# A Mamba and mixture-of-experts layer on eight cores: the first two conv blocks in fp32 from unscaled weights, and a new order of the middle

## The chip, the cores and the metric

One Trainium2 chip, eight NeuronCores in two dies (cores 0 to 3 and 4 to 7). The program is the same on every core, and no core waits for another. The metric is the device time of one execution, in microseconds (us), of the slowest core. Engines: TensorE (PE in the rows, PEld its weight loads), VectorE (DVE), ScalarE (ACT), GpSimd (POOL) and SyncE (SP), which issues all transfers.

## The reference

The input is 4 sequences of 1024 tokens of 256 features. For each token a layer norm, then two branches whose results are added to the input:

```python
x = L0_attn_hidden_states
xn = _layernorm(x, axis=-1)
x = x + _L0_attn_ref(xn, ...) + _L0_ffn_ref(xn, ...)

# in _L0_attn_ref (a Mamba-2 layer: 32 heads of 64, 8 groups, state 32)
zxbcdt = (hidden_states @ W_in + b_in) * mup_vector
...
xBC = silu(conv(xBC) + conv_b)            # 4 taps along the tokens
dt = softplus(dt + dt_bias)
a = exp(dt * -exp(A_log))
db = dt[..., None, None] * x[..., None] * Bh[:, :, :, None, :]
states = associative_scan(combine, (a, db), axis=1)
y = (states . Ch + D_param * x) * silu(z)
y = (grouped rms norm of y) * norm_w
return y @ W_out + b_out

# in _L0_ffn_ref: a shared expert (704) with a sigmoid gate, and 8 experts (176), the best 2 of a softmax
return shared_out + sparse_out
```

## The kernel before

**Tiling.** Each core has 512 tokens of its own and the 512 preceding tokens of the same sequence (zeros for the first half of a sequence). Of the preceding tokens only what the state at their end needs is computed: 18 conv blocks (of 128 channels) with their taps, and from them one state. Channels stand on the 128 partitions and tokens along the free side, so a block of a projection is a 128x512 product into one PSUM bank.

**Numbers.** A projection is computed from fp16 parts. The weights of one matrix are scaled by a power of two, cut into a high fp16 part (ScalarE, `split_high`, L1018, passes at L1023, L1025 and L1027) and a low fp16 part (VectorE's `split_low`, L1449, or GpSimd's, L1269), and three products high x high, high x low and low x high are added (`pairs`, L609 to L612; six matmuls a block, `project`). The scale comes from the largest diagonal entry of the weights' gram matrix: gram on TensorE (`gram`, L651), diagonal on VectorE (`norms`, L1422), spread over the partitions on TensorE (`spread_diagonal`, L668), maximum on VectorE, a power on GpSimd (`largest`, L1263), the rest on VectorE (`scale`, L1432). There are four such matrices: WX (x, B, C), WGU (gate and up of the experts), WDOWN and WZ; each is cut in pieces (four for each). In a split with `for_gpsimd=True` ScalarE scales the piece in place first (a pass more), and GpSimd subtracts; with False ScalarE makes one pass, and VectorE scales and subtracts.

**Stages.** (1) From 0 to about 31 us: norm and turn of the preceding tokens, gram and scale of WX, its split, and the first conv blocks. (2) From there to about 190 us: an order written out by hand, `MAIN` (L106), which every engine walks through and of which each takes the steps that concern it. (3) A scan over 32 steps of 4 chunks and 8 groups, with the gate projection z between. (4) The gates, the norm and the output projection.

**Steps of `MAIN` that matter here.** "feed" p projects the conv blocks 2p and 2p+1 of the preceding tokens on TensorE and copies each out of its bank twice on ScalarE (`conv_input`, L1047: L1052 the shifted input with `ev_scale`, L1053 the last tap with `tap_scale`). "conv" p is the other three taps of that pair on VectorE (L1552, six instructions). "silu", "turn" and "states" follow from these on ScalarE and TensorE. "experts" n is expert block n: a gate and an up projection (L742), ScalarE's silu of the gate (L1137) and, in "inner" n on VectorE, gate times up (L1649) and times the routing weight (L1655). "hidden high" and "hidden low" split the result, "down" n multiplies by the down weights. "gram", "norms", "spread", "largest" and "scale" are the steps above. "high" is a one-pass split, "split" a two-pass one, "low" is the low part on VectorE and "split low" on GpSimd. "route" and "dt" are VectorE's routing and step sizes, "weigh b" is the weighting of B by the decays (L1601), "tokens" the turn of the own tokens, "ends" GpSimd's copy of the last three columns of a block, "after" a wait of GpSimd that only sets its order.

**What holds an engine up.** Each engine takes its steps strictly in this order. Banks go round in rings: `a_bank` has three (feed, turn, gate, own), `d_bank` three or two (gram, spread, small products, up, routing weight), and a product waits until the third-last user of its ring was copied out (`a_slot`, L595; `d_slot`, L601). A feed is copied out only when the conv four blocks earlier is done, because its buffer `u` has four places.

All the transfers of weights are issued at the start (L551 to L563), except the down weights, which wait for the low parts of WX.

## Time and profile before

| | us |
|---|---|
| median of 3 runs (lowest, highest) | 341.38 (339.55, 342.85) |
| profiled execution | 341.13 |
| its span on the slowest core, core 1 | 339.3 |
| spans of the eight cores | 334.1 to 339.3 |

| engine on core 1 | busy us | share of the span |
|---|---|---|
| TensorE, matmuls | 302.3 | 89% |
| TensorE, weight loads | 194.0 | 57% |
| VectorE | 255.7 | 75% |
| ScalarE | 200.7 | 59% |
| GpSimd | 102.8 | 30% |

The profiled execution is 0.25 us shorter than the median, and 1.83 us of it lie around the span. A share of the span is a mean over stages with different limits, so the stages are read apart. The granted clock is a share of TensorE's 2.4 GHz: 0.50 is its other level of 1.2 GHz.

### The profile page before, as it was taken

Reading aid. Unit: us, or ns where it says so; the run is one execution under the profiler, and the core shown is the slowest. Engines: PE = TensorE matmul, PEld = TensorE weight load, DVE = VectorE, ACT = ScalarE, POOL = GpSimd, SP = SyncE. Lnnn points to the kernel's source line nnn. Section 1 sums busy time; section 2 is a strip of 40 time slices with the busy share of each in tenths; the row PEclk is TensorE's granted clock in tenths of the full one; section 3 lists DMA queues with packets and bytes.
Section 4 is the critical chain, followed back from the end, with each engine's and each line's share of the span. In section 5 each row is a group of like instructions: output and inputs, shape, how many; then the busy total and the mean of one; then the engine's idle time right before and its main releaser. Section 6 shows DMA issues by size and latency. Waiting matters only on the chain.

```text
span 339.3 us, 6306 instructions; the slowest of 8 cores (334.1 to 339.3 us)
## 1 busy us (share of the span) xinstructions
PE 302.3 (89%) x2423; PEld 194.0 (57%) x2423; DVE 255.7 (75%) x479; ACT 200.7 (59%) x375; POOL 102.8 (30%) x109
## 2 busy tenths in 40 slices
PE   0748987489899999999999899997979999999996
PEld 0715744126455555444444459996957887456884
DVE  3069798987997677889998848879999554964443
ACT  1268073468989989785957355377562577961000
POOL 2130210232523464173314153235532130630300
PEclk9969897959999999989989999999997999998989
DMA  7998400000000000010000282138001010000001
GB/s 205 314 338 270 190 2 0 0 0 3 0 2 1 2 3 1 17 47 0 2 1 0 54 238 85 32 56 257 18 15 33 3 33 0 2 1 0 2 0 62
DMA packets 8157, 19.41 MB, mean 57 GB/s; under 512 B 1024, under 2 KB 5728, under 8 KB 7232
## 3 DMA queue, kind: packets, MB, share of 16 engines
...
## 4 chain that ended last, share of the span: by engine, by line
PE 69%; DVE 15%; DMA 7%; issue 3%; ACT 3%; SPq 2%; POOL 1%; DVEq 0%; ACTq 0%; POOLq 0%
PE bank L610 11%; PE bank L611 10%; PE bank L612 10%; PE bank L994 9%; DMA xbc<-w_gu 7%; PE bank L854 4%; PE bank L843 4%; PE bank L660 3%; DVE late L1552 2%; PE bank L698 2%; PE bank L815 2%; PE bank L797 2%; DVE gu_l L1809 2%; PE bank L805 2%; PE bank L806 2%
## 5 line engine op out<-in xcount | busy, mean ns | idle before, releaser
L1552 DVE SCALAR_TENSOR_TENSOR arena<-arena,parm 128x512 f32<-128x512 f32 x45 | 34.8, 819 | 5.1 <-ACT arena L1053 4.3
L1052 ACT ACTIVATE arena<-bank,ev_bias,ev_scale 128x512 f32<-128x512 f32 x29 | 22.8, 786 | 21.8 <-PE bank L612 14.4
L610 PE MATMUL bank<-xh,gu_h 128*128 128x512 f16 (+1 forms) x68 | 27.5, 405 | 5.1 <-DVE arena L1649 5.0
L1194 ACT ACTIVATE late<-bank,da 128x128 f32<-128x128 f32 x64 | 17.6, 379 | 23.1 <-PE bank L806 23.1
L1552 DVE SCALAR_TENSOR_TENSOR late<-arena,parm,late 128x512 f32<-128x512 f32 x42 | 30.2, 767 | 1.0 <-ACT late L1053 1.0
L994 PE MATMUL bank<-gu_l,xbc 128*128 128x256 f32 x128 | 30.8, 404 | 0.0
L994 PEld LDWEIGHTS bank<-gu_l,xbc 128*128 128x128 f32 x128 | 25.8, 203 | 4.9 <-issue 0.8
L611 PE MATMUL bank<-xl,gu_h 128*128 128x512 f16 (+1 forms) x68 | 27.7, 407 | 0.0
L612 PE MATMUL bank<-xh,gu_l 128*128 128x512 f16 (+1 forms) x68 | 27.7, 407 | 0.0
L1751 DVE SCALAR_TENSOR_TENSOR xbc<-xbc,parm,bank 128x128 f32<-128x128 f32 x64 | 19.2, 341 | 9.9 <-PE bank L854 9.4
L1782 DVE SCALAR_TENSOR_TENSOR wd_l<-bank,gv,wd_l 128x256 f32<-128x256 f32 x32 | 14.0, 480 | 16.2 <-PE bank L994 15.4
L1313 POOL TENSOR_TENSOR arena<-arena 128x512 f16<-128x512 f32 (+1 forms) x9 | 12.3, 1374 | 34.4 <-ACT arena L1116 25.6
L843 PE MATMUL bank<-arena 128*128 128x128 f32 x128 | 19.0, 291 | 3.5 <-DVE arena L1660 2.4
L610 PE MATMUL bank<-late,wx_h 128*128 128x512 f16 (+1 forms) x40 | 16.6, 423 | 5.6 <-DVE wx_l L1452 4.9
L1322 POOL TENSOR_TENSOR arena<-sc,cf 128x1024 f32<-128x1024 f32 x8 | 15.1, 1893 | 20.3 <-DVE sc L1729 15.6
L1552 DVE SCALAR_TENSOR_TENSOR late<-late,parm 128x512 f32<-128x512 f32 x27 | 21.1, 780 | 0.0
L1194 ACT ACTIVATE arena<-bank,da 128x128 f32<-128x128 f32 x64 | 17.7, 385 | 4.1 <-PE bank L806 4.1
L660 PE MATMUL bank<-xbc 128*128 128x128 bf16 (+1 forms) x110 | 10.1, 250 | 11.1 <-DMA xbc<-w_x 9.8
L1649 DVE SCALAR_TENSOR_TENSOR arena<-bank,in_scale,arena 128x512 f32<-128x512 f32 (+1 forms) x17 | 12.7, 745 | 9.4 <-PE bank L612 6.4
L843 PEld LDWEIGHTS bank<-arena 128*128 128x128 f32 x128 | 16.6, 197 | 5.1 <-DVE arena L1660 2.9
L1053 ACT ACTIVATE late<-bank,late 128x512 f32<-128x512 f32 x23 | 18.2, 790 | 0.0
L1137 ACT ACTIVATE arena<-bank,down_s 128x512 f32<-128x512 f32 (+1 forms) x17 | 11.8, 692 | 9.0 <-PE bank L612 8.9
...
## 6 DMA issues: line engine op xcount, KB each, us to landing
...
```

Of the source, the lines that this page charges most:

```text
L610: mm(o, wh, rh, start=start, stop=False)
L611: mm(o, wh, rl, start=False, stop=False)
L612: return mm(o, wl, rh, start=False, stop=stop)
L660: last = mm(b[0:m, 0:m], w, w, start=i == 0 and k == 0, stop=i == PIECES[j] - 1 and k + P >= width, skip_group_check=True)
L843: mm(b[:, span(pr)], sbd[:, g, pr * P:(pr + 1) * P], crep[:, g, :], start=pr == 0, stop=False, skip_group_check=True)
L994: last = mm(b[:, j * D:(j + 1) * D], xbc[:, n, span(2 * k + j)], wo[:, n, :], start=n == 2 * g, stop=n == 2 * g + 1)
L1052: fn(u[n % RU][:, TAPS - 1:UW], b[:, :], ACT.Identity, bias=ev_bias[:, j:j + 1], scale=ev_scale[:, j:j + 1])
L1053: ins = fn(acc[n % RACC], b[:, :], ACT.Identity, bias=tap_bias[:, k:k + 1], scale=tap_scale[:, k:k + 1])
L1194: ins = fn(lb[s % 4][:, span(h)], b[:, span(h)], ACT.Exp, bias=da_own[:, q, 4 * g + h:4 * g + h + 1])
L1322: gp.tensor_tensor(sbd[:, 4 * b:4 * b + 4, :].rearrange("p g (h w) -> p g h w", h=4), sc[:, 4 * b:4 * b + 4, :].unsqueeze(2).broadcast_to( ...
L1552: ins = v.scalar_tensor_tensor(a, uu[:, j:j + TT], w, a, ALU.mult, ALU.add)
L1751: ins = v.scalar_tensor_tensor(xx, xx, d_par[:, 2 * g + k:2 * g + k + 1], b[:, span(k)], ALU.mult, ALU.add)
```

## The change

The conv blocks 0 and 1 of the preceding tokens are no longer projected from the split weights. TensorE multiplies the fp32 weights as they came (`raw_x[0]`) with the fp32 tokens, as soon as its spread for the WX scale is issued, and ScalarE copies the result out with `mup` and a new vector `tap_plain` in place of the scaled ones. VectorE makes `tap_plain` and `tap_bias` while it waits for the spread, and `ev_scale` and `tap_scale` after the first low piece. On ScalarE the two blocks stand behind the high part of x piece 0; the pieces 1 to 3 are now steps of `MAIN` ("x high", "x low").

`MAIN` is written in another order. In its first part: feed 2 stands between the gram of WGU and its spread; silu 0 comes ahead of WGU's scale; the routing comes ahead of the norms of WDOWN; inner 1 and the scale of WDOWN come ahead of conv 2; feed 3 stands between the expert blocks 0 and 1. Other pieces go to GpSimd: before, VectorE made the low parts of WGU 0, 1, 2 and of WDOWN 2, 3, and GpSimd those of WGU 3 and of WDOWN 0, 1; now VectorE makes WGU 0, 1, 3, and GpSimd WGU 2 and WDOWN 0 to 3. Some later steps (turn, states, down, own conv, own silu) change places by one or two. In the scan a few gate blocks come one or two steps earlier, the second split of WZ one step later, and the second addition of the expert result at step 31 in place of 21.

```diff
-LOW_X_ON_DVE = 4
+PLAIN = 2
-Z_GRAM_AT, Z_SCALE_AT, Z_SPLIT_AT = 5, 7, (8, 9, 11, 13)
+Z_GRAM_AT, Z_SCALE_AT, Z_SPLIT_AT = 5, 7, (8, 10, 11, 13)
-TOTAL_AT = {5: 0, 21: 1}
+TOTAL_AT = {5: 0, 31: 1}
-Z_AT = {18: 0, 19: 1, 21: 2, 22: 3, 26: 4, 27: 5, 28: 6, 29: 7}
-GATES_AT = 31
+Z_AT = {18: 0, 19: 1, 20: 2, 22: 3, 24: 4, 25: 5, 26: 6, 29: 7}
+GATES_AT = 30
 MAIN = [
...
-    ("silu", 0), ("inner", 1), ("high", (WGU, 1)), ("hidden high", 0), ("silu", 1), ("high", (WGU, 2)),
+    ("split", (WGU, 2)), ("scale", WDOWN), ("silu", 1), ("spread", WDOWN), ("hidden high", 1), ("experts", 2),
...
@@ ring_a
-    out = [("xn", 0, c) for c in range(KC)]
+    out = [("xn", 0, c) for c in range(KC)] + [("pu", n) for n in range(PLAIN)]
@@ TensorE
+            pe.wait_ge(a_done.sem, a_done.at(("xn", 0, KC - 1)))
+            for n in range(PLAIN):
+                b = a_slot(("pu", n))
+                for c in range(KC):
+                    last = mm(b[:, :], raw_x[0][:, c * CB * P + n * P:c * CB * P + (n + 1) * P], x32[0][:, c, :],
+                              start=c == 0, stop=c == KC - 1)
+                last.then_inc(a_full.sem, 1)
             pairs_ready(0)
@@ ScalarE
-                fn(u[n % RU][:, TAPS - 1:UW], b[:, :], ACT.Identity, bias=ev_bias[:, j:j + 1], scale=ev_scale[:, j:j + 1])
-                ins = fn(acc[n % RACC], b[:, :], ACT.Identity, bias=tap_bias[:, k:k + 1], scale=tap_scale[:, k:k + 1])
+                if item[0] == "pu" and n < PLAIN:
+                    scale, tap = mup[:, j:j + 1], tap_plain[:, n:n + 1]
+                else:
+                    scale, tap = ev_scale[:, j:j + 1], tap_scale[:, k:k + 1]
+                fn(u[n % RU][:, TAPS - 1:UW], b[:, :], ACT.Identity, bias=ev_bias[:, j:j + 1], scale=scale)
+                ins = fn(acc[n % RACC], b[:, :], ACT.Identity, bias=tap_bias[:, k:k + 1], scale=tap)
...
-            for i in range(CHUNKS):
-                split_high(WX, i, i >= LOW_X_ON_DVE)
+            split_high(WX, 0, False)
+            act.wait_ge(s_tap, 1)
+            for n in range(PLAIN):
+                conv_input(("pu", n), PREV_ORDER[n], n)
@@ VectorE
-            scale(WX)
-            link(v.tensor_scalar(ev_scale[:, NX:NIN], mup[:, NX:NIN], down_s[:, WX:WX + 1], None, ALU.mult))
...
-            v.tensor_tensor(tap_scale, ev_scale[:, NX:NIN], last_tap, ALU.mult)
+            first = PREV_ORDER[0]
+            v.tensor_tensor(tap_plain, mup[:, NX + first:NX + first + PLAIN], last_tap[:, first:first + PLAIN], ALU.mult)
...
+            scale(WX)
             split_low(WX, 0, s_lo_x[0])
+            link(v.tensor_scalar(ev_scale[:, NX:NIN], mup[:, NX:NIN], down_s[:, WX:WX + 1], None, ALU.mult))
+            v.tensor_tensor(tap_scale, ev_scale[:, NX:NIN], last_tap, ALU.mult).then_inc(s_tap, 1)
             token_stats(1)
             token_norm(1)
-            for i in range(1, LOW_X_ON_DVE):
-                split_low(WX, i, s_lo_x[i])
```

Where the instructions stand. TensorE at the start of the program, from the last gram of WX (L660) and the spread (L671) on; `late` holds the fp16 tokens, `arena` the fp32 ones, `xbc` the fp32 weights. Before:

```order
L660 MATMUL bank<-xbc 128x128 x20
L671 MATMUL bank<-late,one 128x128
L610 MATMUL bank<-late,wx_h 128x512
L611 MATMUL bank<-late,wx_h 128x512
L612 MATMUL bank<-late,wx_l 128x512
```

Now:

```order
L660 MATMUL bank<-xbc 128x128 x20
L671 MATMUL bank<-late,one 128x128
L885 MATMUL bank<-arena,xbc 128x512 x4
L610 MATMUL bank<-late,wx_h 128x512
L611 MATMUL bank<-late,wx_h 128x512
```

The four fp32 products at L885 are blocks 0 and 1; the fp16 matmuls behind them begin with block 2.

GpSimd from the low part of the own tokens (`xl`) on; `gmax` is the power of a scale (here WDOWN's), the subtraction into `arena` a "hidden low", the one into `gu_l` the low part of WGU piece 2. Before:

```order
L1283 TENSOR_TENSOR xl<-arena,xh 128x512 x2
L1296 COPY hist<-arena 128x3
L1296 COPY hist<-late 128x3
L1313 TENSOR_TENSOR arena<-arena 128x512
L1296 COPY hist<-arena 128x3 x2
L1267 TENSOR_TENSOR gmax<-gmax,half 128x1
```

Now:

```order
L1298 TENSOR_TENSOR xl<-arena,xh 128x512 x2
L1311 COPY hist<-arena 128x3
L1311 COPY hist<-late 128x3
L1287 TENSOR_TENSOR gu_l<-wd_l,gu_h 128x2048
L1282 TENSOR_TENSOR gmax<-gmax,half 128x1
L1328 TENSOR_TENSOR arena<-arena 128x512
```

The power of WDOWN's scale now stands behind the low part of WGU piece 2.

VectorE from the last step of dt (`da`) on; L1552 (now L1567) are the taps of conv 2, L1649 and L1655 (now L1664 and L1670) are inner 1, `gmax` to `out_scale` is WDOWN's scale, `gu_l` are low parts of WGU. Before:

```order
L1539 TENSOR_SCALAR da<-da 128x256
L1552 SCALAR_TENSOR_TENSOR late<-arena,parm,late 128x512 x6
L1649 SCALAR_TENSOR_TENSOR arena<-bank,in_scale,arena 128x512
L1655 TENSOR_TENSOR arena<-arena,bank 128x512
L1439 TENSOR_REDUCE gmax<-bank 128x1
L1441 TENSOR_SCALAR gmax<-gmax 128x1
L1444 TENSOR_SCALAR up_s<-gmax 128x1
L1445 TENSOR_SCALAR up_s<-up_s 128x1
L1446 RECIPROCAL down_s<-up_s 128x1
L1615 TENSOR_SCALAR out_scale<-out_scale,down_s 128x1
L1452 SCALAR_TENSOR_TENSOR gu_l<-wd_l,up_s,gu_h 128x2048
L1452 SCALAR_TENSOR_TENSOR gu_l<-wd_h,up_s,gu_h 128x2048
```

Now:

```order
L1554 TENSOR_SCALAR da<-da 128x256
L1664 SCALAR_TENSOR_TENSOR arena<-bank,in_scale,arena 128x512
L1670 TENSOR_TENSOR arena<-arena,bank 128x512
L1454 TENSOR_REDUCE gmax<-bank 128x1
L1456 TENSOR_SCALAR gmax<-gmax 128x1
L1459 TENSOR_SCALAR up_s<-gmax 128x1
L1460 TENSOR_SCALAR up_s<-up_s 128x1
L1461 RECIPROCAL down_s<-up_s 128x1
L1630 TENSOR_SCALAR out_scale<-out_scale,down_s 128x1
L1567 SCALAR_TENSOR_TENSOR late<-arena,parm,late 128x512 x6
```

Conv 2 went behind inner 1 and the scale, and the low part of piece 2 (`wd_l`) left VectorE.

## Rows read from the trace of the kernel before

**Rows 1.** Stages, core 1: busy PE, PEld, DVE, ACT, POOL (count), clock, DMA share, GB/s

```profile
47.10:90.00 42.90, 33.13 (x159) 15.82 (x163) 38.07 (x75) 26.49 (x34) 10.51 (x12) 0.84 0.00 1
...
122.00:200.00 78.00, 76.78 (x457) 37.02 (x456) 66.29 (x97) 58.38 (x100) 28.71 (x36) 0.95 0.10 26
200.00:339.30 139.30, 130.77 (x1278) 103.00 (x1276) 97.64 (x201) 64.90 (x171) 41.33 (x27) 0.96 0.15 44
```

**Rows 2.** The chain that ended last, core 1, 0 to 125 us: start, length, what

```profile
8.56 23.06 DMA xbc<-w_gu
31.67 3.98 PE bank L660 x66
...
93.12 1.06 PE bank L698 x8
```

**Rows 3.** TensorE, core 1, in order of time: first split block, spread of WGU

```profile
22.08 0.59 PE L610 MATMUL bank<-late,wx_h 128*128 128x512 f16 x1 [4.93 <-DVE wx_l L1452]
...
36.02 0.49 PE L671 MATMUL bank<-late,one 128*128 128x128 f32 x2 [0.39 <-DVE late L1428]
```

**Rows 4.** TensorE, core 1, from 300 us: fp32 products of the output projection

```profile
302.90 3.46 PE L994 MATMUL bank<-gu_l,xbc 128*128 128x256 f32 x15
```

**Rows 5.** TensorE, core 7: start of the gram of WGU, and its spread

```profile
33.55 1.89 PE L660 MATMUL bank<-xbc 128*128 128x128 bf16 x16 [2.45 <-DMA xbc<-w_gu]
39.26 0.49 PE L671 MATMUL bank<-late,one 128*128 128x128 f32 x2 [0.38 <-DVE late L1428]
```

**Rows 6.** Busy time, core 7, the first 3 us of that gram; columns as in rows 1

```profile
33.50:36.50 3.00, 2.95 (x28) 2.96 (x29) 2.56 (x4) 0.17 (x1) 0.00 (x0) 0.50 0.88 262
```

**Rows 7.** VectorE, core 1, in order of time, idle time before in brackets

```profile
35.67 0.29 DVE L1428 TENSOR_TENSOR late<-bank,cf 128x128 f32<-128x128 f32 x1 [0.92 <-PE bank L660]
...
63.27 4.06 DVE L1552 SCALAR_TENSOR_TENSOR late<-arena,parm,late 128x512 f32<-128x512 f32 x6
67.25 0.74 DVE L1649 SCALAR_TENSOR_TENSOR arena<-bank,in_scale,arena 128x512 f32<-128x512 f32 x1
...
68.70 0.28 DVE L1439 TENSOR_REDUCE gmax<-bank 128x1 f32<-128x128 f32 x1
...
69.84 0.15 DVE L1444 TENSOR_SCALAR up_s<-gmax 128x1 uint32<-128x1 uint32 x1 [0.67 <-POOL gmax L1267]
...
70.67 2.35 DVE L1452 SCALAR_TENSOR_TENSOR gu_l<-wd_l,up_s,gu_h 128x2048 f16<-128x2048 f32 x1
...
83.06 0.75 DVE L1649 SCALAR_TENSOR_TENSOR arena<-bank,in_scale,arena 128x512 f32<-128x512 f32 x1 [2.02 <-PE bank L612]
...
84.84 4.87 DVE L1601 TENSOR_TENSOR arena<-bank,w_end 128x512 f32<-128x512 f32 x8
```

**Rows 8.** TensorE, core 1: routing weight of expert block 0; up projection of block 2

```profile
53.15 0.39 PE L763 MATMUL bank<-cmbb,cb 96*128 96x512 bf16 x1 [0.85 <-DVE cmbb L1467]
...
68.05 0.61 PE L610 MATMUL bank<-xh,gu_h 128*128 128x512 f16 x1 [5.03 <-DVE arena L1649]
```

**Rows 9.** ScalarE, core 1: the two passes of a split, WGU piece 3

```profile
110.68 2.28 ACT L1023 ACTIVATE xbc<-xbc,up_s 128x2304 f32<-128x2304 f32 x1
112.99 2.12 ACT L1025 ACTIVATE gu_h<-xbc 128x2304 f16<-128x2304 f32 x1
```

**Rows 10.** GpSimd, core 1: low parts of a down piece and of WGU piece 3

```profile
82.37 2.25 POOL L1272 TENSOR_TENSOR wd_l<-xbc,wd_h 128x1088 f16<-128x1088 f32 x1 [5.81 <-ACT wd_h L1025]
...
115.19 4.94 POOL L1272 TENSOR_TENSOR gu_l<-xbc,gu_h 128x2304 f16<-128x2304 f32 x1 [5.48 <-ACT gu_h L1025]
```

**Rows 11.** Busy time, core 1, two stretches; columns as in rows 1

```profile
53.00:57.00 4.00, 3.85 (x10) 1.43 (x11) 3.38 (x7) 1.01 (x2) 0.00 (x0) 0.57 0.00 0
...
100.00:120.00 20.00, 19.48 (x167) 10.01 (x164) 12.72 (x19) 19.82 (x29) 8.07 (x7) 1.00 0.01 1
```

**Rows 12.** VectorE, core 1: one tap of conv 5 (L1552)

```profile
96.33 1.65 DVE L1552 SCALAR_TENSOR_TENSOR late<-late,parm 128x512 f32<-128x512 f32 x1
```

**Rows 13.** GpSimd, core 1: the subtraction beside it

```profile
95.83 1.60 POOL L1313 TENSOR_TENSOR late<-arena,late 128x512 f16<-128x512 f32 x1 [4.14 <-DVE arena L1655]
```

78 lines of the change are left out of this document (41 added, 37 removed).

## The prediction

> **What bounds the kernel now.** I read the stages of the core first, then the chain that ended last, then TensorE's waits, and last the queue of each engine around them. In the stage table [rows 1] TensorE is busy 76.78 of 78.00 us from 122 to 200 us: there it is the bound. It is not from 47.1 to 90 us, where it is busy 33.13 of 42.90 us, at a mean clock of 0.84, while VectorE is busy 38.07. The chain [rows 2] says what holds the first 90 us. It begins with the transfer of the gate and up weights, 23.06 us long from its issue, which lets TensorE start at 31.67 us; then comes the gram over these weights (66 matmuls, 3.98 us), and from there mostly VectorE's serial work: the routing, the step sizes dt, conv 2, inner 1, the scale of the down weights with GpSimd's power between, and the weighting of B, whose end at 89.7 us releases the first state product. So a change in the first 90 us is worth what it takes out of that VectorE chain, and no more; from there on TensorE must have stayed fed.
>
> **The change part by part.**
>
> *The two plain blocks.* TensorE waits 4.93 us for the first split of the x weights [rows 3]. The change fills this with 4 fp32 products of 128x512. In the trace 15 fp32 instructions of 256 columns take 3.46 us [rows 4], 0.23 each; a product is two of them, so one of 512 columns is about 0.92 and four are 3.7 us (7.4 at 1.2 GHz). They replace 12 fp16 matmuls of 512 columns, which at 2.4 GHz take 512/2400 = 0.213 us each, 2.6 us. Either way they are done by 25 us, and nothing on TensorE can pass 31.67 us, because the gram waits for the transfer. The removed wait of 4.93 us is therefore worth 0: what is late next is the same transfer. ScalarE copies the two plain blocks out before it splits x pieces 1 to 3, and VectorE makes two small scale vectors after the first low piece instead of ahead of it. That moves conv 0 later by some 0.75 us, and VectorE's wait of 0.92 us for the gram's result [rows 7] covers it. Bounds: 0 and +0.4.
>
> *The clock at the gram.* This is the price of the part before. TensorE now has only blocks 2 and 3 and the turn of the own tokens between 22 and 31.67 us, some 4 us of work. ScalarE, from 19 us on, passes four x pieces of 1280 columns (1.2 us each by 2.12 for 2304 [rows 9]) and copies the two plain blocks out (1.4 each), so it comes to block 2 at about 27 us; the second half of the turn needs that bank and ends near 28.7. TensorE thus idles some 2.5 us before the turn and 3 us after it. In the trace of before core 1 idles little there and goes from the gram's start to the spread in 36.02 - 31.67 = 4.35 us [rows 2, 3]. Core 7 idled 2.45 us first, and it shows a granted clock of 0.50 (1.2 GHz) in the 3 us after; it needs 39.26 - 33.55 = 5.71 us [rows 5, 6]: 1.36 more. As the idle time is now longer, I charge +1.4. Bounds: 0 (the clock stays up) and +2.0 (all 66 matmuls of 3.98 us at half rate would be +4.0, but on core 7 the low clock lasted 3 us, not to the end). The gram's delay lies on VectorE's chain in full, since conv 0 ends before it and conv 1, the scale and the small products are queued behind it. Block pair 2, now between gram and spread, costs nothing: its 2.6 us and the spread are over before VectorE has done conv 1 (4.06 us) and asks for it. The small products, now behind both, end just as VectorE comes to them, up to 0.3 us late, which the bound of +2.0 holds. The routing ahead of the norms of WDOWN swaps two steps ahead of the same product: 0.
>
> *Inner 1 ahead of conv 2, and the gate/up piece 2 on GpSimd.* Before, inner 1 stood behind conv 2 (six taps, 4.06 us), and TensorE waited 5.03 us for the bank that inner 1 frees [rows 7, 8]. Now inner 1 follows dt at once, at 63.3 instead of 67.25 us, so that wait shrinks by 4 us. But the step behind it is the down scale, and in it VectorE waits for GpSimd's power, 0.67 us before [rows 7]. GpSimd now has the low half of piece 2 (2048 columns) queued ahead of that power. Its one row of this kind is 4.94 us for 2304 columns, so 4.4 us; from the two others (2.25 for 1088) it would be 4.2 [rows 10]. When does it start? TensorE gets past the first expert block at 53.15 us [rows 8]; then 12 matmuls of block pair 3 and 6 of gate 1 follow. The clock there is 0.57 in the mean [rows 11]; with nine at 0.43 and nine at 0.21 us gate 1 stands at 59.2. ScalarE takes half a us to catch up and 0.6 for gate 1, then one pass for piece 1 and two for piece 2. Two passes of 2304 columns took 2.28 and 2.12 us [rows 9], so at 2048 columns three passes are 1.9 + 2.0 + 1.9 = 5.8. Piece 2 is ready at 66.0, its low half at 70.4, the power at 71.0. VectorE has been waiting since 65.2: inner 1 and the first half of the scale took from 67.25 to 69.84 - 0.67 = 69.17 before, 1.9 us, and start at 63.3 now. So the wait is 5.8 us instead of 0.67, and the scale, 0.83 us from there, ends at 71.8 us, against 70.67 before.
>
> From there to the end of the weighting of B VectorE has before: two low pieces of 2.3, inner 2 with 1.45 (as inner 1, 67.25 to 68.70), conv 3 with 4.0, the tail 0.4, a wait of 2.02 for TensorE, and 6.65 for inner 3 and the weighting (83.06 to 84.84 + 4.87 = 89.71): 19.1 us [rows 7]. After: conv 2 with 4.0, inner 2, one low piece, conv 3, tail, inner 3, weighting: 18.8 us and no wait, as TensorE is ahead: 71.8 + 18.8 = 90.6. The term is +0.9. If the clock is not low from 53 us on, gate 1 comes 1.9 us earlier: -1.0. These are its bounds.
>
> *Behind the weighting.* TensorE then has the token turn of pair 2 behind it already; eight transposes of 1.06 us [rows 2] go: -1.1. Bounds: -1.1 and 0.
>
> *ScalarE's extra passes.* Three pieces now get a second pass (2.0 and twice some 1.1) and one loses it (2.28); two table loads more fall into its idle time before 47 us. Between 100 and 120 us ScalarE is busy 19.82 of 20.00 us [rows 11], so what is added near there counts. I see two waits that are new: the turn of pair 5 behind a state product, and silu 7 right behind conv 7, some 2 us in all, of which TensorE's queue covers half. I take +0.9; bounds 0 and +2.4.
>
> *The last part.* In the scan the diff moves some gate blocks one or two steps forward, one split one step back, and one addition from step 21 to 31. From 200 us on TensorE lacks 139.30 - 130.77 = 8.53 us [rows 1]; VectorE's norm scaling and sum over the state set most of that, and these stay. I take -0.3; bounds -1.0 and +1.0.
>
> *Sum.* 0 + 1.4 + 0.9 - 1.1 + 0.9 - 0.3 = +1.8 us. The profiled execution took 341.13 us (span 339.3 and 1.83 around it), 0.25 under the median of the runs, 341.38. So 342.9 us. From the bounds: 341.13 - 3.1 = 338.0 and 341.13 + 6.7 = 347.8; with each term off by half of its bounds at most, 340 to 345.
>
> **A rule weighed.** GpSimd gains 4.4 + 2 x 2.25 us of low pieces and gives up 4.94. In the trace one conv tap took 1.65 us while a GpSimd subtraction of 1.60 us ran from 95.83 [rows 12, 13]; six taps undisturbed take 4.06 [rows 7], so some 0.9 us was lost. Down piece 2 now starts on GpSimd behind inner 5, just where VectorE begins conv 5, and down piece 3 beside the own-token taps. The sum has 0 for this, as I count some 4 us of idle VectorE behind conv 5, where it waits for the gate of block 6. The Trainium skill (SBUF — State Buffer, "Who interferes with whom") has a rule that speaks against the change: a VectorE instruction with two SBUF inputs and a GpSimd instruction that reads SBUF exclude each other, whoever came first holding the port to its end. The row agrees with it; if it acted on the path at both places, the sum would be that of the rival below, 344.7 instead of 342.9.
>
> **The rivals.**
> - *Faster: the power is not late.* If gate 1 and the split of piece 2 come early enough, VectorE's wait stays near 0.67 us and the scale ends at 66.7 instead of 71.8; the 5.03 us wait is then really gone. For it: TensorE's wait is the longest of the trace [rows 8]. Against it: six ScalarE and GpSimd steps in a row would have to start 5 us earlier than the first expert block lets them. Time: 342.9 - 5.1 = 337.8.
> - *Slower: TensorE falls back to 1.2 GHz between 71 and 90 us.* ScalarE's queue holds the gate of expert block 2 behind the down scale, and that of block 3 behind a split which waits for VectorE's low piece at about 80; I count TensorE waits of 2.2, 1.2 and 3.3 us there. If two of them each leave 3 to 4 us at the low clock, TensorE loses some 3.4 us; what it has in hand over the weighting of B is under 1 us, so +2.7. It decides once block pair 5 starts later than 86 us. Time: 345.6.
> - *Slower by GpSimd.* Both down pieces hold up VectorE's taps, each by the 0.9 us of the row, and on the path: +1.8, 344.7 us. (At most it is the whole 2.25 us each, if the tap comes just behind the start: +4.5.)
> - *Nothing of it reaches the path:* the gram keeps its clock and all else cancels, 341.1; I count this with the forecast.
>
> **How the numbers follow.** The forecast (342.9, little change) gets 0.52, the late power not late 0.18, the low clock 0.20, GpSimd's hold 0.10. A measurement here tells a change of about 1% from none: 338.0 to 344.8 us. The forecast stays within it, and GpSimd's rival just does; so 0.62 same, 0.18 faster, 0.20 slower. The range reaches to the faster rival with half a us beyond it and to the slow one with 1 us: 337.2 to 346.5.
>
> **What would show it.** Right: the gram starts when the transfer lands, as before; several cores show the low clock in it; VectorE has a wait of 4 to 6 us for GpSimd's power near 66 to 71 us, and the wait of 5.03 us on TensorE is down to 2; the first state product starts 0 to 3 us later than 89.7. Wrong: a gram that starts earlier, a power that VectorE hardly waits for, or a gain or loss that arises behind 122 us, where I see nothing.

## The result, and the profile after

The changed kernel takes 347.06 us (median of 4 runs, 346.02 to 348.6), the kernel before beside it 340.47: ratio 1.020, 95% interval 1.0164 to 1.0235. The forecast was 342.9 us with a range of 337.2 to 346.5; the time lies above it. The profiled execution took 347.63 us, with a span of 345.8 us on the slowest core, core 0.

Where the time went is read from milestones, each counted from the start of the gram of WGU on its core, and each the median of the eight cores (in brackets the difference of before and after). The "first combine" is TensorE's first product with the routing weights (L763 in [rows 8]).

| from, to | before | after | |
|---|---|---|---|
| first instruction to the gram's start | 31.69 | 32.36 | (+0.67) |
| gram's start to the first combine on TensorE | 21.40 | 23.32 | (+1.92) |
| first combine to the end of WDOWN's scale | 17.55 | 16.88 | (-0.67) |
| WDOWN's scale to the end of the weighting of B | 18.78 | 22.64 | (+3.86) |
| weighting of B to own block 0 on TensorE | 31.69 | 32.12 | (+0.43) |
| own block 0 to the first step of the scan | 81.14 | 81.57 | (+0.43) |
| first step of the scan to TensorE's last product | 130.95 | 131.47 | (+0.52) |

So most of the loss arises ahead of the first state product, in two pieces: 1.9 us at the gram, and 3.9 us between the scale and the weighting. The small differences of the first row and the last two lie within what single executions scatter: the five runs below that keep the changed kernel's start (e1, e1b, e2, e3, e11) begin the gram at 31.44 to 32.02 us, and e4, whose last part is that of before, has 80.39 and 128.95 us in the last two rows. The stages of core 0 of the changed kernel, columns as in [rows 1], from its first up projection to the end of the weighting, and the two stretches that answer to the last two of [rows 1]:

```profile
50.27:95.67 45.40, 33.32 (x151) 16.05 (x151) 38.25 (x71) 28.95 (x36) 15.96 (x11) 0.88 0.00 1
129.49:208.00 78.51, 74.50 (x459) 35.80 (x459) 70.04 (x97) 58.09 (x99) 34.76 (x39) 1.00 0.09 25
208.00:345.80 137.80, 129.84 (x1276) 102.78 (x1274) 96.71 (x201) 64.65 (x169) 42.84 (x27) 0.97 0.14 45
```

The first stretch is 2.5 us longer than before, with TensorE and VectorE about as busy as they were; GpSimd went from 10.51 to 15.96 us and ScalarE from 26.49 to 28.95. The two late stretches have hardly changed in length. (Ratios leave out disturbed executions, at most half of a kernel's, and as e13's profiled one was disturbed on four cores, its milestones are the median of the other four.)

*At the gram.* TensorE on core 0, start of the gram, and where a wait of 5.03 us stood before [rows 5, 8]; then busy time in the first 3 us of the gram, which answers to [rows 6]:

```profile
32.34 1.89 PE L660 MATMUL bank<-xbc 128*128 128x128 bf16 x16 [3.22 <-DMA xbc<-w_gu]
...
66.21 0.39 PE L610 MATMUL bank<-xh,gu_h 128*128 128x512 f16 x1 [2.77 <-DVE arena L1664]
```

```profile
32.30:35.30 3.00, 2.96 (x28) 2.97 (x29) 3.00 (x5) 0.00 (x0) 0.00 (x0) 0.50 1.02 335
```

TensorE idles 3.22 us ahead of the gram and the granted clock in it is 0.50; it is 0.50 to 0.56 on all eight cores, where before two of the eight were at 0.50 and 0.51 and six at 1.00. The wait of 5.03 us (6.84 or 6.85 on five of the eight cores of before) is 2.77 us on all eight; the forecast had it down to 2.

*Between scale and weighting.* VectorE on core 0 in order of time (L1567 is a tap, L1616 the weighting; answers to [rows 7]), and GpSimd beside it (answers to [rows 10, 13]):

```profile
65.41 0.74 DVE L1664 SCALAR_TENSOR_TENSOR arena<-bank,in_scale,arena 128x512 f32<-128x512 f32 x1
...
72.25 0.15 DVE L1459 TENSOR_SCALAR up_s<-gmax 128x1 uint32<-128x1 uint32 x1 [4.91 <-POOL gmax L1282]
...
73.07 5.02 DVE L1567 SCALAR_TENSOR_TENSOR late<-arena,parm,late 128x512 f32<-128x512 f32 x6
...
83.71 0.75 DVE L1567 SCALAR_TENSOR_TENSOR late<-late,parm 128x512 f32<-128x512 f32 x1
84.37 2.73 DVE L1567 SCALAR_TENSOR_TENSOR late<-arena,parm,late 128x512 f32<-128x512 f32 x1
87.03 1.64 DVE L1567 SCALAR_TENSOR_TENSOR late<-late,parm 128x512 f32<-128x512 f32 x1
...
90.79 4.88 DVE L1616 TENSOR_TENSOR arena<-bank,w_end 128x512 f32<-128x512 f32 x8
```

```profile
67.64 4.06 POOL L1287 TENSOR_TENSOR gu_l<-wd_l,gu_h 128x2048 f16<-128x2048 f32 x1 [20.72 <-ACT gu_h L1032]
71.66 0.55 POOL L1282 TENSOR_TENSOR gmax<-gmax,half 128x1 f32<-128x1 f32 x1
72.17 1.16 POOL L1328 TENSOR_TENSOR arena<-arena 128x512 f16<-128x512 f32 x1
73.28 1.97 POOL L1311 COPY hist<-arena 128x3 f32<-128x3 f32 x3
...
75.87 1.67 POOL L1328 TENSOR_TENSOR arena<-arena 128x512 f16<-128x512 f32 x1
84.31 2.25 POOL L1287 TENSOR_TENSOR wd_l<-xbc,wd_h 128x1088 f16<-128x1088 f32 x1 [6.77 <-ACT wd_h L1032]
86.52 1.59 POOL L1328 TENSOR_TENSOR late<-arena,late 128x512 f16<-128x512 f32 x1
91.53 2.25 POOL L1287 TENSOR_TENSOR wd_l<-xbc,wd_h 128x1088 f16<-128x1088 f32 x1 [3.41 <-ACT wd_h L1032]
```

The reader is to see three things. VectorE waits 4.91 us for the power, which stands behind the subtraction for WGU's piece 2 on GpSimd. Conv 2 takes 5.02 us for its six taps instead of 4.06. In conv 3 a tap that starts 0.06 us after a subtraction takes 2.73 us and ends 0.54 us behind it; the next meets the second subtraction (86.52 to 88.11) and ends 0.56 us behind that one. Conv 3 takes 6.9 us instead of 4.06. The weighting, with one operand in PSUM, takes 4.88 us beside a like subtraction from 91.53, as before [rows 7].

TensorE waits 2.22 and 3.59 us in this stretch, the second time up to 84.96, and its clock is low behind that; busy time of core 0, columns as in [rows 1]:

```profile
84.00:88.00 4.00, 3.04 (x8) 1.15 (x9) 4.00 (x3) 3.07 (x5) 3.69 (x2) 0.57 0.02 4
```

*Ahead of the scale* something went the other way, and the sum of the prediction has no term for it. In the kernel before, GpSimd's hidden block 0 already held up VectorE's step sizes (dt), which lie on the path. One step of dt and the subtraction beside it, core 1 of before; then the same step, core 0 of the changed kernel:

```profile
60.52 1.27 DVE L1535 SCALAR_TENSOR_TENSOR late<-late 128x256 f32<-128x256 f32 x1
```

```profile
60.21 1.30 POOL L1313 TENSOR_TENSOR arena<-arena 128x512 f16<-128x512 f32 x1 [16.36 <-ACT arena L1116]
```

```profile
63.50 0.42 DVE L1550 SCALAR_TENSOR_TENSOR late<-late 128x256 f32<-128x256 f32 x1
```

All of dt took 9.18 to 9.31 us on the eight cores of before and takes 8.32 or 8.33 now, as the new order moves hidden block 0 behind the power. So the change took one such hold of 0.85 to 0.99 us off the path, and put larger ones on it.

### The profile page after: what moved, and what is told of

It reads as the page before. It is cut to its first block, busy times and chain, and to the rows that moved or that the text cites. A ratio compares the mean times of both kernels' runs of the same rounds, so it can differ in the third digit from the quotient of the medians.

```text
span 345.8 us, 6297 instructions; the slowest of 8 cores (339.6 to 345.8 us)
## 1 busy us (share of the span) xinstructions
PE 299.9 (87%) x2419; PEld 193.9 (56%) x2419; DVE 259.2 (75%) x478; ACT 206.5 (60%) x379; POOL 113.7 (33%) x111
## 4 chain that ended last, share of the span: by engine, by line
PE 34%; DVE 21%; issue 5%; ACT 4%; DVEq 0%; POOL 0%; ACTq 0%; POOLq 0%
PE bank L1001 9%; DVE late L1567 8%; PE bank L843 4%; DVE arena L1567 4%; PE bank L854 4%; PE bank L610 3%; PE bank L612 2%; PE bank L611 2%; PE bank L815 2%; DVE gu_l L1826 2%; PE bank L797 2%; DVE arena L1664 1%; PE bank L805 1%; PE bank L806 1%; PE bank L984 1%
## 5 line engine op out<-in xcount | busy, mean ns | idle before, releaser
L1567 DVE SCALAR_TENSOR_TENSOR late<-arena,parm,late 128x512 f32<-128x512 f32 x42 | 36.7, 921 | 1.2 <-ACT late L1064 1.2
L1567 DVE SCALAR_TENSOR_TENSOR arena<-arena,parm 128x512 f32<-128x512 f32 x45 | 34.6, 816 | 0.4 <-issue 0.4
L1063 ACT ACTIVATE arena<-bank,ev_bias,ev_scale 128x512 f32<-128x512 f32 x27 | 21.2, 784 | 15.1 <-PE bank L612 13.4
L611 PE MATMUL bank<-xl,gu_h 128*128 128x512 f16 (+1 forms) x68 | 27.0, 397 | 0.0
L612 PE MATMUL bank<-xh,gu_l 128*128 128x512 f16 (+1 forms) x68 | 26.8, 394 | 0.0
L1567 DVE SCALAR_TENSOR_TENSOR late<-late,parm 128x512 f32<-128x512 f32 x27 | 22.8, 844 | 0.0
L660 PE MATMUL bank<-xbc 128*128 128x128 bf16 (+1 forms) x110 | 10.6, 261 | 13.6 <-DMA xbc<-w_x 10.4
L1664 DVE SCALAR_TENSOR_TENSOR arena<-bank,in_scale,arena 128x512 f32<-128x512 f32 (+1 forms) x17 | 12.7, 746 | 11.2 <-PE bank L612 7.5
L1388 POOL TENSOR_TENSOR arena<-arena 128x512 f32<-128x512 f32 x8 | 11.8, 1475 | 23.6 <-ACT arena L1197 20.6
L610 PE MATMUL bank<-late,wx_h 128*128 128x512 f16 (+1 forms) x36 | 13.7, 390 | 5.8 <-ACT arena L1150 4.1
```

What stands on the lines that cost most here:

```text
L610: mm(o, wh, rh, start=start, stop=False)
L611: mm(o, wh, rl, start=False, stop=False)
L612: return mm(o, wl, rh, start=False, stop=stop)
L1063: fn(u[n % RU][:, TAPS - 1:UW], b[:, :], ACT.Identity, bias=ev_bias[:, j:j + 1], scale=scale)
L1567: ins = v.scalar_tensor_tensor(a, uu[:, j:j + TT], w, a, ALU.mult, ALU.add)
L1664: v.scalar_tensor_tensor(h, b[0:m, :], in_scale[0:m, 0:1], gact[n % 2][0:m, :], ALU.mult, ALU.mult).then_inc(d_done.sem, 1)
```

## The experiments

Three theories of the loss: *cold gram* (the low clock, 1.9 us), *late power* (4.2 us more wait, against the 4.0 us of conv 2 that went behind the scale), *shared access* (a VectorE instruction with two operands in SBUF and a GpSimd subtraction hold each other up, conv 2 and 3, 3.9 us). In the rows `bank` is in PSUM, and `arena`, `late` and `parm` are in SBUF. The rivals: the loss sits in the start or in the last part, or it is TensorE's and ScalarE's queues that set own block 0. The table has all runs; each ratio is to runs of the kernel before taken beside that run, and is of the slowest core, while the milestones are medians of one execution, so that the two need not agree to a microsecond. Milestones as above, from the gram's start (the scale of before, e4 and e6 has conv 2 in front of it, that of the others behind it). The diffs below show only the steps that move.

| kernel | ratio to before (95%) | gram | combine | scale | weighting ends | own 0 |
|---|---|---|---|---|---|---|
| before | 1 | 31.69 | +21.40 | +38.95 | +57.73 | +89.42 |
| after | 1.020 (1.0164 to 1.0235) | 32.36 | +23.32 | +40.20 | +62.84 | +94.96 |
| e4_plain_alone | 1.0047 (1.0024 to 1.0070) | 31.67 | +23.70 | +41.30 | +59.28 | +91.03 |
| e5_order_alone | 1.0177 (1.0143 to 1.0210) | 31.61 | +21.93 | +39.15 | +61.79 | +93.96 |
| e6_tables_alone | 0.9981 (0.9963 to 1.0000) | 31.56 | +21.41 | +38.95 | +57.95 | +89.74 |
| e1_conv3_alone | 1.0248 (1.0209 to 1.0287) | 31.83 | +23.82 | +40.70 | +64.39 | +97.80 |
| e1b_conv3_alone | 1.0105 (1.0056 to 1.0154) | 31.44 | +23.73 | +40.60 | +60.75 | +92.06 |
| e2_power_first | 1.0161 (1.0105 to 1.0218) | 31.71 | +23.45 | +36.11 | +61.67 | +94.35 |
| e3_wgu2_on_vector | 1.0102 (1.0072 to 1.0132) | 32.02 | +23.97 | +36.61 | +61.51 | +93.14 |
| e7_feed2_ahead | 1.0222 (1.0160 to 1.0283) | 33.56 | +21.69 | +38.56 | +61.21 | +92.81 |
| e10_warm_in_time | 1.0178 (1.0151 to 1.0205) | 32.62 | +21.67 | +38.56 | +61.20 | +93.98 |
| e8_all_three | 1.0042 (1.0010 to 1.0075) | 34.07 | +21.89 | +34.55 | +56.94 | +88.49 |
| e9_four | 1.0007 (0.9979 to 1.0035) | 32.14 | +21.67 | +34.32 | +57.22 | +88.80 |
| e9b_no_plain | 0.9989 (0.9963 to 1.0016) | 31.81 | +21.92 | +34.57 | +57.46 | +89.05 |
| e11_block1_waits | 1.0170 (1.0139 to 1.0201) | 31.64 | +23.90 | +40.77 | +62.52 | +95.17 |
| e12_warm_conv3 | 1.0036 (1.0006 to 1.0065) | 32.49 | +21.95 | +39.44 | +59.57 | +90.68 |
| e13_no_plain_block1 | 0.9971 (0.9941 to 1.0000) | 31.51 | +22.16 | +34.80 | +56.31 | +87.52 |

**e4_plain_alone** and **e5_order_alone** cut the change in two. In e4 the list of after begins, and the list and tables of before follow; in e5 no block is plain.

```diff
 MAIN = [
+    ("x low", 1), ("x high", 1), ("x high", 2), ("x high", 3), ("x low", 2), ("x low", 3),
-    ("after", ("conv", 1)), ("ends", 0), ("feed", 0), ("conv", 0), ("feed", 1),
+    ("after", ("conv", 1)), ("ends", 0), ("conv", 0), ("feed", 1),
...
```

```diff
-PLAIN = 2
+PLAIN = 0
...
-    ("x low", 1), ("x high", 1), ("x high", 2), ("x high", 3), ("feed", 1), ("x low", 2), ("x low", 3), ("ends", 0),
+    ("x low", 1), ("x high", 1), ("x high", 2), ("x high", 3), ("x low", 2), ("x low", 3), ("feed", 0), ("feed", 1),
+    ("ends", 0),
```

> The kernel before with the two plain blocks alone (their matmuls ahead of the x pieces' scale, their bias and tap parts), all else in the order and with the tables of before. Cold gram: the plain blocks are done before the transfer of the expert weights lets the gram begin, TensorE has idled ahead of it and its matmuls run at the low clock; the first combine ends about 1.9 us later after the gram's start than before, and the end comes 1.9 us later, ratio 1.003 to 1.008. Order: the loss sits in the middle list and not in the start; ratio 0.998 to 1.002, and own block 0 starts at +89 to +90 us from the gram, as before. Under both the tap chain of blocks 4 to 7 (conv 2, conv 3) stays at 4.0 to 4.1 us each.

> The changed kernel with no plain block: blocks 0 and 1 go from the split x pieces as before, and the middle list, the x pieces in it and the later tables are those of the changed kernel. Order (late power and GpSimd's subtractions beside taps): own block 0 starts at least 4 us later from the gram than before (+93 to +95), conv 3 takes 6 to 7 us, and the time is 1.012 to 1.018 of before. Cold gram alone: TensorE is fed up to the gram, the clock there is the full one, and the time is within 0.5% of before.

The start alone costs 0.47% (1.6 us) and brings the late combine (+23.70), with conv 2 and 3 at 4.06 us; the order without the plain blocks costs 1.77% (6.0 us), with conv 3 at 6.9 us. The order carries most of the loss; the start carries the cold gram.

**e6_tables_alone.**

```diff
-Z_GRAM_AT, Z_SCALE_AT, Z_SPLIT_AT = 5, 7, (8, 9, 11, 13)
+Z_GRAM_AT, Z_SCALE_AT, Z_SPLIT_AT = 5, 7, (8, 10, 11, 13)
...
-TOTAL_AT = {5: 0, 21: 1}
+TOTAL_AT = {5: 0, 31: 1}
...
-Z_AT = {18: 0, 19: 1, 21: 2, 22: 3, 26: 4, 27: 5, 28: 6, 29: 7}
-GATES_AT = 31
+Z_AT = {18: 0, 19: 1, 20: 2, 22: 3, 24: 4, 25: 5, 26: 6, 29: 7}
+GATES_AT = 30
```

> The kernel before with the four tables of the last part (steps of the z pieces, of the totals, of the z blocks and the gates) as changed, all else as before. My sum has -0.3 us for it: ratio 0.997 to 1.001, everything up to the scan as before. Rival (the tables cost part of what the order seems to cost): ratio 1.004 or more.

-0.2% (-0.6 us): the last part is not where the loss is.

**e1_conv3_alone**, then **e1b_conv3_alone**: GpSimd's subtraction is kept off conv 3.

```diff
-    ("hidden low", 1), ("split low", (WDOWN, 0)), ("silu", 2),
+    ("silu", 2),
...
-    ("hidden low", 2),
+    ("after", ("conv", 3)), ("split low", (WDOWN, 0)), ("hidden low", 1), ("hidden low", 2),
```

> The changed kernel, GpSimd's subtraction of WDOWN's piece 0 and of hidden block 1 put behind a wait for conv 3. Shared access of VectorE and GpSimd: conv 3 falls from 6.9 us to 4.0 to 4.4, the weighting of B ends 2.4 to 2.9 us earlier from the gram (+60.5 instead of +63.3), own block 0 and the end come 2 to 2.9 us earlier than in the changed kernel, ratio to before about 1.011 to 1.014. Rival (conv 3 is long because it waits for TensorE's or ScalarE's data): conv 3 stays at 6 to 7 us and the ratio at 1.018 to 1.022. Second rival (the subtraction is needed at once): conv 3 is short, but TensorE waits for the delayed subtractions and the end moves by less than 1 us.

Conv 3 took 4.06 us on all eight cores, and yet the time did not fall: the ratio of 1.0248 is, if anything, above the changed kernel's, and own block 0 came 2.8 us later. VectorE of core 0 in that run:

```profile
87.29 0.75 DVE L1664 SCALAR_TENSOR_TENSOR arena<-bank,in_scale,arena 128x512 f32<-128x512 f32 x1 [3.25 <-POOL arena L1328]
...
88.75 1.88 DVE L1610 TENSOR_TENSOR w_end<-w_end,dt 128x128 f32<-128x128 f32 x1
```

Inner 3 waits 3.25 us for the buffer of hidden block 1, whose low part was delayed too, and the product of w_end and dt (0.28 us in the changed kernel) takes 1.88 beside the subtractions that were moved there. So the run shows the mechanism, and says nothing of its price; e1b leaves hidden block 1 where it was.

```diff
-    ("hidden low", 1), ("split low", (WDOWN, 0)),
+    ("hidden low", 1), ("after", ("conv", 3)), ("split low", (WDOWN, 0)),
```

> The changed kernel with one wait more: GpSimd's subtraction of WDOWN's piece 0 waits for conv 3; hidden block 1 keeps its place ahead of it (in e1_conv3_alone its delay became a wait of VectorE's inner 3). Shared access: conv 3 falls from 6.9 us to 4.0 to 4.3, the subtraction of 2.25 us then stands beside VectorE's reads of PSUM (tail, inner 3), which the traces so far show unchanged beside it; the weighting of B ends 2 to 2.9 us earlier from the gram, own block 0 starts at +92 to +93, ratio to before 1.010 to 1.015. Rival (TensorE's and ScalarE's queues set own block 0): conv 3 is short, own block 0 stays at +94.3 to +95.5 and the ratio at 1.017 to 1.023. It can also come back as in e1: the product of w_end and dt, two operands in SBUF, waits up to 2.2 us for GpSimd.

VectorE of core 0 around the place, and GpSimd beside it:

```profile
83.50 0.74 DVE L1567 SCALAR_TENSOR_TENSOR late<-arena,parm,late 128x512 f32<-128x512 f32 x1
84.17 0.74 DVE L1567 SCALAR_TENSOR_TENSOR late<-late,parm 128x512 f32<-128x512 f32 x1
...
85.26 0.75 DVE L1664 SCALAR_TENSOR_TENSOR arena<-bank,in_scale,arena 128x512 f32<-128x512 f32 x1
86.11 0.69 DVE L1670 TENSOR_TENSOR arena<-arena,bank 128x512 f32<-128x512 f32 x1
86.72 0.67 DVE L1610 TENSOR_TENSOR w_end<-w_end,dt 128x128 f32<-128x128 f32 x1
```

```profile
84.99 2.25 POOL L1287 TENSOR_TENSOR wd_l<-xbc,wd_h 128x1088 f16<-128x1088 f32 x1 [8.32 <-DVE late L1567]
```

One wait on GpSimd, and the ratio falls to 1.0105: the taps take 0.74 us again, the two steps of inner 3, which read PSUM, keep 0.75 and 0.69 beside the same 2.25 us, and the weighting ends 2.1 us earlier. (The taps give 2.9; 0.4 goes to a combine that is as much later in this run, and 0.4 to the product of w_end and dt.) Own block 0 gains 2.9, 0.8 more than the weighting. With that goes TensorE's clock behind the weighting: columns as above, cores 0 and 1 of the changed kernel, then core 0 of e1b.

```profile
95.00:105.00 10.00, 9.23 (x81) 3.92 (x85) 7.73 (x13) 7.94 (x12) 1.16 (x1) 0.67 0.00 0
...
95.00:105.00 10.00, 10.00 (x108) 5.24 (x109) 9.36 (x13) 9.94 (x15) 2.65 (x3) 1.00 0.01 2
```

```profile
95.00:105.00 10.00, 10.00 (x93) 5.13 (x83) 9.90 (x15) 9.94 (x14) 3.60 (x6) 1.00 0.01 2
```

In the changed kernel five cores are at 0.67 to 0.87 there and start own block 0 at +94.95 to +97.15; the three at 1.00 start it at +93.54 to +93.62. In e1b all eight are at 1.00 and at +91.7 to +92.3. Ahead of it TensorE waits in the changed kernel; core 0:

```profile
92.93 0.63 PE L698 MATMUL bank<-cf,late 128*128 128x128 f32 x4 [0.99 <-ACT arena L1064]
...
94.27 0.69 PE L698 MATMUL bank<-cf,late 128*128 128x128 f32 x4 [0.71 <-ACT late L1064]
95.77 0.58 PE L610 MATMUL bank<-arena,wd_h 128*128 128x512 f16 x1 [0.80 <-issue]
```

In e1b no core waits more than 0.18 us from 88 to 100 us. Which of the cores lose the clock does not follow from the weighting alone: in e7 below, cores 0 and 2 end it at +61.20 and +61.19 and are at 0.91 and 1.00 from 95 to 105 us. What decides it there stays open.

**e2_power_first** moves the power ahead of the subtraction for WGU's piece 2, and with that the subtraction onto conv 2.

```diff
-    ("split low", (WGU, 2)), ("low", (WGU, 1)), ("largest", WDOWN),
+    ("largest", WDOWN), ("split low", (WGU, 2)), ("low", (WGU, 1)),
```

> The changed kernel, GpSimd's power for WDOWN put ahead of its subtraction for WGU's piece 2. Late power: the wait falls from 4.9 us to 0.7 and WDOWN's scale ends 4.2 us earlier. Shared access then predicts that the subtraction (4.06 us) stands beside conv 2, whose six taps grow from 5.0 us to 7.5 to 9.2; the weighting of B ends only 0 to 1.7 us earlier, ratio 1.013 to 1.021. Without shared access conv 2 stays at 5.0 us or below, the weighting ends 4 us earlier, ratio 1.006 to 1.010.

VectorE, core 0, and the subtraction on GpSimd:

```profile
66.36 0.15 DVE L1459 TENSOR_SCALAR up_s<-gmax 128x1 uint32<-128x1 uint32 x1 [0.67 <-POOL gmax L1282]
...
67.18 7.93 DVE L1567 SCALAR_TENSOR_TENSOR late<-arena,parm,late 128x512 f32<-128x512 f32 x6
```

```profile
66.28 4.07 POOL L1287 TENSOR_TENSOR gu_l<-wd_l,gu_h 128x2048 f16<-128x2048 f32 x1
```

The wait falls by 4.2 us and conv 2 grows from 5.02 to 7.93: 1.2 of the 4.2 us remain at the weighting, and the ratio of 1.0161 is not clear of the changed kernel's. Late power and shared access are one debt: GpSimd's 4 us are paid as a wait or as stretched taps.

**e3_wgu2_on_vector** takes the piece off GpSimd.

```diff
-    ("split", (WGU, 2)), ("scale", WDOWN),
+    ("high", (WGU, 2)), ("scale", WDOWN),
...
-    ("split low", (WGU, 2)), ("low", (WGU, 1)),
+    ("low", (WGU, 2)), ("low", (WGU, 1)),
```

> The changed kernel, piece 2 of WGU split as in before: ScalarE in one pass, the low part by VectorE (2.35 us) instead of GpSimd (4.06 us). Late power: VectorE's wait for GpSimd's power falls from 4.9 us to 0.5 to 1.5, WDOWN's scale ends about 4 us earlier from the gram, the added low part takes 2.35 back, and the weighting of B ends 1.5 to 2.5 us earlier; ratio to before 1.012 to 1.016. Rival (the wait is covered, other work of VectorE is late anyhow): the 2.35 us come on top, ratio 1.024 to 1.028. Shared access: with GpSimd some 4 us earlier its later subtractions (hidden low 0 and 1, WDOWN's piece 0) fall on conv 2 instead of conv 3, so one of the two convs stays above 5 us.

The wait is 0.67 us, the scale 3.6 us earlier, and VectorE pays 2.35 for the piece: 1.3 us earlier at the weighting, 1.8 at own block 0, ratio 1.0102, somewhat better than expected. Conv 3 stays at 6.95.

**e7_feed2_ahead** and **e10_warm_in_time** fill TensorE's idle time ahead of the gram; e10 has both edits, e7 the second alone.

```diff
-    ("x low", 1), ("x high", 1), ("x high", 2), ("x high", 3), ("feed", 1),
+    ("x low", 1), ("x high", 1), ("feed", 1), ("x high", 2), ("x high", 3),
...
-    ("tokens", 1), ("gram", WGU), ("norms", WGU), ("feed", 2),
+    ("tokens", 1), ("feed", 2), ("gram", WGU), ("norms", WGU),
```

> The changed kernel, feed 2 put ahead of the gram of WGU, in TensorE's idle time before the transfer. Cold gram: TensorE works to within 1 us of the gram, the clock in the gram is 1.00 instead of 0.50, the spread comes 4.4 us behind the gram's start as before, the first combine at +21.2 to +21.9 instead of +23.3, and the time falls by 1.4 to 2.2 us, ratio 1.013 to 1.017. Rival (the start is covered by the later wait for the power): the first combine comes earlier, own block 0 and the time don't (within 0.5 us; ratio 1.018 to 1.022).

> The changed kernel, feed 2 ahead of the gram of WGU as in e7_feed2_ahead, and ScalarE's high parts of x pieces 2 and 3 behind feed 1, so that feed 1 frees its banks 2.6 us earlier and feed 2 ends before the transfer does. Cold gram as a loss of its own: the gram starts at 31.3 to 32.4 us as in the changed kernel, the spread comes 4.4 us behind it, the first combine at +21.7 instead of +23.3, the time falls by 1.2 to 2 us, ratio 1.013 to 1.017. Rival (the start is not on the path that ends last, or the clock only falls elsewhere): ratio 1.018 to 1.023.

In e7 the gram is warm, but feed 2 waits for a bank and ends after the transfer: the gram starts 1.2 us later, and the time does not fall. In e10 it starts at 32.62 us, 0.3 us later than in the changed kernel and 0.6 or more later than in the other five runs with the changed kernel's start. TensorE on core 0 of e10, idle time in brackets, and the clock in the gram:

```profile
30.60 0.38 PE L610 MATMUL bank<-late,wx_h 128*128 128x512 f16 x1 [1.27 <-ACT arena L1045]
...
31.90 1.08 PE L660 MATMUL bank<-xbc 128*128 128x128 bf16 x16
```

```profile
32.00:35.00 3.00, 3.00 (x56) 3.00 (x53) 3.00 (x5) 0.37 (x1) 0.00 (x0) 1.00 0.90 290
```

The combine and the weighting come 1.65 us earlier from the gram, but own block 0 only 1.0, and the ratio of 1.0178 lies between the two expectations (its interval reaches into both), so this run does not decide between them. Behind the weighting five of the eight cores are still at a clock of 0.81 to 0.88 from 95 to 105 us. So the same start was run with conv 3 free:

**e12_warm_conv3** has the edits of e1b and of e10.

> e1b_conv3_alone with the start of e10_warm_in_time: the gram is warm and conv 3 free, only the late power and conv 2 stay. If the cold gram's 1.65 us reach the end where nothing hides them: own block 0 at +90.2 to +90.8 (+92.06 in e1b), ratio 1.004 to 1.008. If they are covered behind the weighting: own block 0 at +91.3 or later and the ratio as in e1b, 1.009 to 1.012.

Ratio 1.0036, where e1b has 1.0105 (the intervals just meet); own block 0 at +90.68 instead of +92.06, and all eight cores at 1.00 from 95 to 105 us. So what the cold gram costs reaches own block 0, and the end, where nothing behind it eats the gain.

**e8_all_three** (e7, e3 and e1b together) and **e9_four** (the same with e10's start, and a wait for conv 2 ahead of GpSimd's hidden block 0), and **e9b_no_plain** (e9's list behind e5's start, feed 2 behind the gram).

```diff
-    ("largest", WDOWN), ("hidden low", 0),
+    ("largest", WDOWN), ("after", ("conv", 2)), ("hidden low", 0),
```

> The changed kernel with the three edits together: feed 2 ahead of the gram (cold gram), WGU's piece 2 back on VectorE (late power), GpSimd's subtraction of WDOWN's piece 0 behind conv 3 (shared access). If the three causes add up: about 2 + 3.5 + 2.5 us come back, own block 0 starts at +88 to +90.5, ratio to before 0.994 to 1.002. If one hides behind another: own block 0 at +91 to +93, ratio 1.004 to 1.010.

> e8_all_three, with ScalarE's high parts of x pieces 2 and 3 behind feed 1 (the gram then starts at 31.5 to 32.5 instead of 34.1 us) and GpSimd's hidden block 0 and the following copies behind a wait for conv 2 (conv 2 then takes 4.0 to 4.2 instead of 5.0 us). If start and shared access cost what the traces show, 1.5 to 2 and 0.9 us come back on e8's 1.0042: ratio 0.995 to 0.999. If the end is set by something else by now: 1.001 to 1.005, with own block 0 no earlier than +88.

> The middle list of e9_four with no plain block: blocks 0 and 1 go from the split x pieces, feed 0 and feed 1 keep TensorE at work up to the gram, feed 2 stands behind it as in the changed kernel. If the two plain blocks gain nothing by themselves (0 in my sum, -0.8 to +1.6 by the runs so far): ratio within 0.3% of e9_four's. If they gain what they take off VectorE's and TensorE's path ahead of the gram: 0.4 to 0.8% slower than e9_four.

With the three causes gone the weighting ends at +56.9, ahead of before, and own block 0 starts at +88.5, as the sum says; the ratio is 1.0042, above the 0.994 to 1.002 expected, since the gram starts 2.4 us later than in before. With the start in time (e9) it is 1.0007: no difference to before that its interval shows. There the wait for conv 2 gained nothing. VectorE, core 0 of e9:

```profile
67.03 4.07 DVE L1567 SCALAR_TENSOR_TENSOR late<-arena,parm,late 128x512 f32<-128x512 f32 x6
72.46 0.75 DVE L1664 SCALAR_TENSOR_TENSOR arena<-bank,in_scale,arena 128x512 f32<-128x512 f32 x1 [1.36 <-POOL arena L1328]
```

Conv 2 is at 4.07 us and inner 2 waits 1.36 for the hidden block that was held back; so 0.995 to 0.999 was too much to expect. With the other start, without the plain blocks (e9b), the time is the same within the intervals, 0.9989.

**e11_block1_waits** and **e13_no_plain_block1** hold back hidden block 1 alone, e11 in the changed kernel, e13 in e9b (there instead of e9's wait).

```diff
-    ("ends", 3), ("hidden low", 1),
+    ("ends", 3), ("after", ("conv", 2)), ("hidden low", 1),
```

> The changed kernel with one wait more: GpSimd's low part of hidden block 1 waits for conv 2; hidden block 0 and the copies stay beside it. If hidden block 1 (1.67 us) is what holds conv 2 and the copies do not: conv 2 falls from 5.0 to 4.1 us, the weighting ends 0.9 us earlier from the gram (+61.9), ratio 1.015 to 1.019. If the copies hold it: conv 2 stays at 4.7 to 5.0 us and the ratio at 1.018 to 1.022. If the wait comes back (inner 3 or the subtraction for WDOWN's piece 0 late): conv 2 short, weighting at +62.5 or later.

> e9b_no_plain with the wait for conv 2 ahead of GpSimd's hidden block 1 instead of hidden block 0, so that inner 2 need not wait for hidden block 0 (1.36 us in e9). Shared access: conv 2 stays at 4.1 us, inner 2 follows at once, the weighting ends 0.9 to 1.3 us earlier from the gram than in e9b (+56.2 to +56.6), own block 0 at +87.8 to +88.3, ratio 0.994 to 0.998. If the end is set elsewhere by now: own block 0 at +88.8 or later, ratio 0.997 to 1.001.

In both conv 2 takes 4.12 us with the copies beside it: hidden block 1 is what holds it. From the scale to the weighting e11 needs 21.75 us, 0.9 less than the changed kernel; its weighting still ends only 0.3 us earlier, as its combine comes 0.6 later (+23.90), and its ratio of 1.0170 is not clear of the changed kernel's. In e13 the weighting ends 1.15 us earlier than in e9b, as shared access has it; its ratio is the lowest, 0.9971 with an interval that ends at 1.0000, and lies in both expectations: at most a little faster than before, not shown to be.

## Why the prediction was wrong

- *The failed step* is the 18.8 us of VectorE work "and no wait" from the scale to the weighting, with 4.0 us each for conv 2 and conv 3, and with it "The sum has 0 for this" on GpSimd's hold. It took 22.64 us, with 5.02 and 6.95 us for the two convs, and the weighting ended 5.1 us later from the gram, where at most 3 had been named as the sign of being right. The prediction had the row that shows the hold [rows 12, 13] and asked only about the two subtractions of pieces 2 and 3 of the down weights, behind inner 5 and beside the own-token taps. The ones that cost stood earlier: by moving conv 2 behind the scale and the subtractions ahead of it, the change put hidden block 1 beside conv 2 (+1.0) and a subtraction and a hidden block beside conv 3 (+2.9). The rival "slower by GpSimd" was the right mechanism at 0.10, at other places than it named; its price, 0.9 each, was the row's, while a subtraction that begins just ahead of a tap costs the 2.0 us of 2.73 - 0.75, near the 2.25 named as its upper end. The runs show it from both sides: off conv 3 the loss halves (e1b), off conv 2 the 0.9 us go (e11), onto conv 2 the taps grow by 2.9 us (e2), and with all three causes taken away the loss is gone (e9).

  The Trainium skill (SBUF — State Buffer, "Who interferes with whom") says that these two kinds of instruction lock each other out for a whole instruction, and that a VectorE instruction with at most one SBUF input does not contend outside the two-port modes. The trace agrees with both halves: a tap ends 0.54 us behind the subtraction that came first, and the weighting keeps 4.88 us.
- *The plain blocks at 0*: right as far as the intervals of some 0.3% tell. They do not move the gram, and e9 and e9b, which differ in the whole start, do not differ in time.
- *The clock at the gram, +1.4*: the mechanism was right, and it struck on every core. It measured 1.92 at the combine and 1.65 at the weighting (e10); from e1b to e12 own block 0 gains 1.4 us, and the ratio falls by 0.7%, some 2.3 us, of which the two intervals leave anything from 0.4 to 4.3. The bounds were 0 and +2.0.
- *The late power*: right. A wait of 5.8 us was forecast, 4.9 came. Taking it away gains only 1.2 to 1.3 us at the weighting, as the piece is then paid on conv 2 (e2) or on VectorE (e3). With clock and power alone the scale was forecast 1.1 + 1.4 us late, and it came 1.25 late: 0.5 more by the clock, 0.9 less by the shorter wait, and 0.9 less by the hold on dt that the change took away. That last gain was not foreseen, and hid part of the loss.
- *Behind the weighting -1.1, ScalarE +0.9*: together -0.2 us; with the taps undisturbed it measured -0.4 (e1b, 31.31 against 31.69) and -0.1 (e9), in the changed kernel +0.4. No run takes the two terms apart. The difference goes with a low clock on five cores at 95 to 105 us, of which e1b and e12 have none.
- *The rival of the low clock*, at 0.20 as a case apart. Between 71 and 90 us it came: TensorE waits 2.22 and 3.59 us there on core 0, where 2.2, 1.2 and 3.3 had been counted, and all eight cores are at 0.50 to 0.75 from 84 to 88 us, where before all were at 1.00. But it was not on the path: VectorE waits for nothing from the scale to the end of the weighting, and e1b, with the same low clock there (0.50 to 0.67), has half the loss. The low clock that cost something, some 0.8 us at own block 0, is the later one, from 95 us on, and it came together with the hold.
- *The last part, -0.3*: borne out where it was run alone, -0.6 us (e6, 0 to -1.3); in the changed kernel it is lost in the scatter of the last two milestones.

The rest of the taps shows what not to count: all 114 taps take 94.1 us in the changed kernel (36.7 + 34.6 + 22.8), 86.1 in before and still 90.3 in e9, which is as fast as before within its interval. The 4.2 us of held-up taps in e9 lie behind the weighting (conv 2 and 3 are at 4.07 and 4.06 us), and from there to own block 0 e9 needs 31.58 us, before 31.69: on that stretch they cost nothing that shows.
